# The third layer's bias leaves TensorE and ScalarE: VectorE takes a maximum with -b3, and b3 W4 is folded into W4's last row

## The chip, the cores and the metric

The kernel runs on one NeuronCore of one Trainium2 chip. The metric is the device time of one execution in microseconds (us), compared by the median of several runs.

## The reference

A graph layer over 12500 nodes and 412500 edges, sorted by destination. Every edge runs through a small network of three hidden layers; the results are summed by destination node, divided by the number of edges of the node, and added to the input.

```python
h  = jnp.maximum(_layernorm(x), 0.0)
x_j, x_i = h[src], h[dst]
msg = jnp.concatenate([x_i, x_j - x_i], axis=-1)     # 64 wide
h = relu(msg @ W1 + b1)                              # 64
h = relu(h @ W2 + b2)                                # 128
h = relu(h @ W3 + b3)                                # 64
m = h @ W4 + b4                                      # 32
s   = segment_sum(m, dst);  cnt = segment_sum(1, dst)
out = x + s / maximum(cnt, 1)
```

The fourth layer is linear, so the kernel sums the third layer's output by node first and applies W4 once per node at the end. The row of ones beside the 64 outputs gives the count, and in W4 that row holds b4.

## The kernel before

A first block (lines 246 to 589) normalises x and writes two tables to device memory: `A_tab`, the part of the first layer that depends on the destination, and `B_tab`, the part that depends on the source, 64 floats for each node. It also starts the first 14 groups of gathers (lines 284 to 286).

The main block (lines 695 to 1004) runs over 806 groups of 512 edges, four tiles of 128; two groups are a unit or pair. Each engine has its own program, in which `step(g, n, u)` is called for every g, and the engines meet in semaphores only. In step g:

- GpSimd (`gather`, line 159) starts indirect DMAs that fetch a row of `B_tab` for each of 128 edges into `B_g`: four in each group at first; from group 48 on four in even and three in odd groups, so seven in a pair. `B_g` holds 16 groups. The gather of group g + 16 waits for `idx_ready`, which ScalarE gives in step g after the first layer of group g (lines 833 to 837).
- TensorE (lines 742 to 810) does, in this order: layer 3 of group g-2 (lines 749 to 757: first a matmul over three rows that writes the bias b3, held as three bf16 parts in `b_k`, into all 256 columns of `z3`; then the four tiles of h2 by W3); the segment sums of group g-3 (lines 758 to 765); layer 2 of group g-1; layer 1 of group g (lines 775 to 790), which at line 782 waits for the gathered rows. In odd steps it ends with 18 matmuls (line 807) that look up the pair's first 128 edges in a low part of the table held on chip.
- ScalarE (lines 812 to 867) does the three ReLUs out of PSUM: `h3` of group g-2 (line 822), `h2` of g-1 (line 828), `h1` of g (line 833), and the indices.
- VectorE (lines 963 to 996) adds the segment sums into the table at an offset that it loads from memory into a register (lines 976 and 977), makes the one-hot `O` of the next group (line 983, both inputs in SBUF), `OT` (line 990, odd steps) or `S_oh` (line 995, even steps), and reduces the looked-up rows in even steps (line 969). In the steps that `slot(g)` names it also sorts the edge words (`pack`): in each of the first 24 groups, and from group 48 to 263 in every third.
- SyncE loads the table windows and the positions of the edges.

A semaphore pair around each hand-over sets the order. In TensorE's step g, `z3` may be written once `h3` of group g-3 is taken; the segment sums wait for `h3` of g-3 and for the addition of g-5.

A last block (from line 1165) multiplies the sums of each node with W4 and writes the output.

Of the kernel before, what the change touches and what calls it, by code (L numbers as in the profile page):

```python
# [6 lines left out]
def build(nc, x, src, dst, W1, b1, W2, b2, W3, b3, W4, b4, out):  # L7
    fp32, bf16, i32 = mybir.dt.float32, mybir.dt.bfloat16, mybir.dt.int32
    i16, u8 = mybir.dt.int16, mybir.dt.uint8
    ACT = mybir.ActivationFunctionType  # L10
    AX = mybir.AxisListType

    P = 128
# [3 lines left out]
    H3 = W3.shape[1]  # L17
# [13 lines left out]
    T = 4  # L31
# [42 lines left out]
    with ctx:  # L74
# [70 lines left out]
        def packed(g):  # L145

            return not isinstance(g, int) or g >= NU
# [445 lines left out]
        def unless_zero(eng, s, count):  # L593

            if not isinstance(count, int) or count > 0:
                eng.wait_ge(s, count)

        with nc.If(flag == 0):
            fast = ExitStack()
            with fast:  # L600
                def fsb(name, shape, dt=fp32):
                    return fast.enter_context(nc.sbuf_tensor(name, shape, dt))

                def fsem(name):
                    return fast.enter_context(nc.semaphore(name))
# [9 lines left out]
                h1 = fsb("h1", [2 * H1, 2, GE // 2])  # L615
                h2 = fsb("h2", [H2, 2, GE])
                h3 = fsb("h3", [P, 2, T, HX])
                word = fsb("word", [QP, S], i32)
                c_a = fsb("c_a", [QP, S])
                c_b = fsb("c_b", [QP, S])  # L620
# [19 lines left out]
                a_in = [fsem(f"a_in{v}") for v in range(UV)]  # L640
                rel_in = [fsem(f"rel_in{v}") for v in range(RR)]
                low_in = [fsem(f"low_in{v}") for v in range(RR)]
                ones_set, fixed_set, blow_in, blow_ch, bl_ready = fsem("ones_set"), fsem("fixed_set"), fsem("blow_in"), fsem("blow_ch"), fsem("bl_ready")
                o_ready, ot_ready, oh_ready = fsem("o_ready"), fsem("ot_ready"), fsem("oh_ready")
                low_mm, low_sum = fsem("low_mm"), fsem("low_sum")
# [6 lines left out]
                def live(g):  # L652
                    return not isinstance(g, int) or 0 <= g < G
# [43 lines left out]
                @fblock.sync  # L697
                def _(sp):
                    sp.dma_start(B_low[:], B_tab[0:LN, :].rearrange("(b p) d -> p b d", p=P)).then_inc(blow_in, 16)

                    def load_words(r):
                        for q0, q1 in ((0, 96), (96, QP)):
                            sp.dma_start(word[q0:q1, :], word_tab[(r * QP + q0) * S:(r * QP + q1) * S].rearrange("(q e) -> q e", e=S)).then_inc(word_in, 16)

                    load_words(0)
                    sp.wait_ge(base_set, 1)

                    def step(g, n, u):
                        v, s = u // 2, u // 2 % RR
                        if isinstance(g, int):  # L710
                            for r in range(1, RC):
                                if g == start(r)[0] - 20:
                                    sp.wait_ge(word_used, r)
                                    load_words(r)
                        if isinstance(g, int) and g == NU:
                            sp.wait_ge(back_out, 32)
                        if isinstance(g, int) and g == ST - 2:
                            sp.wait_ge(back_out, 32 * RC)

                        def rel_half(h):  # L720
                            sp.dma_start(rel_r[:, s, h * GE:(h + 1) * GE],
                                         rel_tab[bass.ds(n * S + h * GE, GE)].partition_broadcast(P)).then_inc(rel_in[s], 16)

                        if u % 2 == 0:
                            unless_zero(sp, ot_ready, n - RR + 1)
                            sp.sem_inc(turn_sp, 1)
                            first = sp.value_load(base_row[0:1, bass.ds(n, 1)], min_val=0, max_val=N - W)
                            sp.dma_start(A_w[:, v, :], A_tab[bass.ds(first * 3, KA), :]).then_inc(a_in[v], 16)
                            rel_half(0)
                        else:  # L730
                            unless_zero(sp, o_ready, g - 2 * RR + 1)
                            sp.sem_inc(turn_sp, 1)
                            rel_half(1)
                            if packed(g):
                                sp.dma_start(low_r[:, s, :], low_tab[bass.ds(n * LC, LC)].partition_broadcast(P)).then_inc(low_in[s], 16)
                    groups(sp, step)
# [4 lines left out]

                @fblock.tensor
                def _(pe):
                    pe.wait_ge(bk_in, 48)

                    def step(g, n, u):
                        h, v = u % 2, u // 2
                        r, t = slot(g)
                        if live(g - 2):
                            b = (u - 2) % 2  # L750
                            pe.wait_ge(h2_ready, g - 1)
                            unless_zero(pe, h3_ready, g - 2)
                            nc.tensor.matmul(z3, ones_b[:], b_k[:].unsqueeze(1).to_broadcast([3, T, H3]), start=True, stop=False)  # L753
                            for j in range(T):
                                last = nc.tensor.matmul(z3[:, j * H3:(j + 1) * H3], h2[:, b, j * P:(j + 1) * P], w3[:],  # L755
                                                        start=False, stop=(j == T - 1))
                            last.then_inc(z3_ready, 1)
                        if live(g - 3):
                            s, b = (u - 3) % U, (u - 3) % 2
# [53 lines left out]
                def _(act):  # L813
                    def step(g, n, u):
                        r, t = slot(g)
                        if live(g - 2):
                            b = (u - 2) % 2
                            act.wait_ge(z3_ready, g - 1)
                            if isinstance(g, int) and g == 2:
                                act.wait_ge(ones_set, 1)  # L820
                            unless_zero(act, seg_ready, g - 3)
                            nc.scalar.activation(h3[:, b, :, 0:H3], z3.rearrange("p (j d) -> p j d", j=T),  # L822
                                                 ACT.Relu).then_inc(h3_ready, 1)
                        if live(g - 1):
                            b = (u - 1) % 2
                            act.wait_ge(z2_ready, g)
# [25 lines left out]
                        if t is not None and 0 <= t - ROUND0 < len(ROUNDS):  # L852
# [9 lines left out]
                            if j1 > js:  # L862
# [1 line left out]
                                nc.scalar.activation(rel_T[:, units, c0:j1 - (2 * T - 1)],  # L864
                                                     bank[6][:, k0 * QP:(j1 - j0) * QP].rearrange("p (j q) -> p q j", q=QP)[:, q0:QP, :],
                                                     ACT.Copy).then_inc(back_cp, 1)
                    groups(act, step, after=2)

                @fblock.vector
                def _(dve):  # L870
                    nc.vector.memset(h3[:], 1.0).then_inc(ones_set, 1)
                    for c, t in ((slice(0, c0[1]), down), (slice(c0[1], c0[2]), up), (slice(c0[2], c0[3]), blk_col)):
                        nc.vector.tensor_copy(fixed[:, c], t[:]).then_inc(fixed_set, 1)
                    nc.vector.tensor_copy(w_p, w_col[:]).then_inc(fixed_set, 1)
# [87 lines left out]

                    def step(g, n, u):
                        h, v = u % 2, u // 2
                        if h == 0 and packed(g) and live(g):

                            dve.wait_ge(low_mm, lows(n))
                            dve.wait_ge(z1_ready, g + 2 - U)
                            nc.vector.tensor_reduce(B_g[:, u + 1, T - 1, :], low_ps.rearrange("p (k d) -> p d k", k=3), AX.X, ALU.add).then_inc(low_sum, 1)  # L969
# [287 lines left out]
```

## Time and profile before

| | |
|---|---|
| median of 3 runs | 3772.8 us (3764.96 to 3776.29) |
| the profiled execution | 3775.41 us |
| its span, first to last instruction | 3773.7 us |
| mean granted TensorE clock | 0.955 of 2.4 GHz |
| busy: TensorE matmul, weight load | 3376.7 us (89%), 2619.2 us (69%) |
| busy: VectorE | 2187.9 us (58%) |
| busy: ScalarE | 1387.9 us (37%) |
| busy: GpSimd | 2821.2 us (75%) |

The rows give the time in which instructions of the program ran on an engine. Register, branch, semaphore and DMA-issuing work of an engine's sequencer does not count as busy, so an engine can be taken up fully at a busy share below 100%; how long it sat between two instructions, and what ended that, is in the views of the waits and of single lines.

### The profile page before, as it was taken

Reading aid. Unit: us, or ns where it says so; the run is one execution under the profiler, and the core shown is the slowest. Engines: PE = TensorE matmul, PEld = TensorE weight load, DVE = VectorE, ACT = ScalarE, POOL = GpSimd, SP = SyncE. Lnnn points to the kernel's source line nnn. Section 1 sums busy time; section 2 is a strip of 40 time slices with the busy share of each in tenths; the row PEclk is TensorE's granted clock in tenths of the full one; section 3 lists DMA queues with packets and bytes.
Section 4 is the critical chain, followed back from the end, with each engine's and each line's share of the span. In section 5 each row is a group of like instructions: output and inputs, shape, how many; then the busy total and the mean of one; then the engine's idle time right before and its main releaser. Section 6 shows DMA issues by size and latency. Waiting matters only on the chain. (4 is left out here: it accounts for less than half of the span.)

```text
span 3773.7 us, 98070 instructions
## 1 busy us (share of the span) xinstructions
PE 3376.7 (89%) x32513; PEld 2619.2 (69%) x32513; DVE 2187.9 (58%) x3210; ACT 1387.9 (37%) x3292; POOL 2821.2 (75%) x2882
## 2 busy tenths in 40 slices
PE   3699899898999899999999999999999999999998
PEld 3577677676777677676677766777676766777777
DVE  7655775776677555555555555455555555555552
ACT  3243334333333333333333333343333333333334
POOL 5777777777777777777777777777777777777773
PEclk9879999999999999999999999999999999999996
DMA  6322222222222222222222222222222222222221
GB/s 174 80 50 48 44 50 49 46 45 49 48 46 44 48 49 47 46 47 46 47 47 46 46 47 46 45 48 47 46 47 47 46 46 47 46 47 46 47 46 26
DMA packets 330304, 189.89 MB, mean 50 GB/s; under 512 B 174168, under 2 KB 280993, under 8 KB 329877
## 3 DMA queue, kind: packets, MB, share of 16 engines
q0 software_dynamic: 91104, 93.41, 13.8%
q1 hardware_dynamic: 238139, 93.68, 10.8%
q8 instruction: 104, 1.70, 0.2%
q14 instruction: 73, 0.60, 0.1%
q10 hardware_dynamic: 884, 0.50, 0.0%
HBM read 172.29 MB, written 11.77 MB: 49 GB/s over the span
## 5 line engine op out<-in xcount | busy, mean ns | idle before, releaser
L164 POOL DMA_INDIRECT B_g<-B_tab,idx x2845 | 2798.8, 984 | 872.7 <-issue 771.3
L995 DVE TENSOR_TENSOR S_oh<-low_r,bank 128x2304 bf16<-128x2304 int16 x379 | 964.9, 2546 | 0.3
L755 PE MATMUL bank<-w,h 128*128 128x64 f32 x6448 | 919.0, 287 | 0.0
L755 PEld LDWEIGHTS bank<-w,h 128*128 128x128 f32 x6448 | 806.8, 197 | 99.6 <-issue 6.7
L969 DVE TENSOR_REDUCE B_g<-bank 128x64 f32<-128x192 f32 x379 | 135.3, 357 | 1139.0 <-PE bank L807 1133.3
L787 PE MATMUL bank<-ident,B_g 128*64 128x128 f32 x6448 | 548.6, 294 | 269.6 <-DMA B_g<-B_tab,idx 259.8
L828 ACT ACTIVATE h<-bank,b2c 128x512 f32<-128x512 f32 x806 | 553.7, 687 | 612.7 <-PE bank L772 612.0
L822 ACT ACTIVATE h<-bank 128x256 f32<-128x256 f32 x806 | 309.1, 383 | 1235.7 <-PE bank L755 1231.8
L807 PE MATMUL bank<-B_l,S_oh 128*128 128x192 bf16 x6822 | 663.7, 255 | 5.3 <-ACT src_T L860 2.7
L787 PEld LDWEIGHTS bank<-ident,B_g 128*64 128x64 f32 x6448 | 369.5, 143 | 377.8 <-DMA B_g<-B_tab,idx 353.1
L807 PEld LDWEIGHTS bank<-B_l,S_oh 128*128 128x128 bf16 x6822 | 573.5, 101 | 79.9 <-issue 76.0
L772 PE MATMUL bank<-h,w 64*128 64x256 f32 x3224 | 587.1, 442 | 0.6 <-ACT h L833 0.6
L833 ACT ACTIVATE h<-bank,b1c 128x256 f32<-128x256 f32 x806 | 381.5, 473 | 472.2 <-PE bank L787 470.2
L763 PE MATMUL bank<-O,h 128*65 128x42 f32 x6448 | 514.4, 232 | 6.0 <-DVE big L977 6.0
L990 DVE TENSOR_TENSOR OT<-rel_r,bank 126x1024 bf16<-126x1024 uint8 x403 | 486.9, 1208 | 6.8 <-DMA rel_r<-rel_tab 6.7
L763 PEld LDWEIGHTS bank<-O,h 128*65 128x65 f32 x6448 | 462.0, 144 | 7.0 <-ACT h L822 6.1
L977 DVE TENSOR_TENSOR big<-bank,big 65x42 f32 x806 | 156.7, 194 | 343.7 <-issue 232.6
L780 PEld LDWEIGHTS bank<-OT,A_w 126*64 126x64 bf16 x1612 | 89.4, 108 | 308.3 <-issue 231.0
L772 PEld LDWEIGHTS bank<-h,w 64*128 64x128 f32 x3224 | 251.1, 191 | 41.4 <-ACT h L833 1.0
L780 PE MATMUL bank<-OT,A_w 126*64 126x256 bf16 x1612 | 247.7, 304 | 29.5 <-DVE OT L990 29.4
L983 DVE TENSOR_TENSOR O<-rel_T,iota_w 128x168 f32<-128x168 f32 x806 | 261.4, 324 | 1.8 <-ACT rel_T L864 1.2
L753 PE MATMUL bank<-b_k,ones_b 3*128 3x256 bf16 x806 | 227.6, 282 | 15.9 <-ACT h L828 2.0
(131 smaller groups left out, 840.4 us busy)
## 6 DMA issues: line engine op xcount, KB each, us to landing
rel_r<-rel_tab SPq DMA_DIRECT2D x806, 64.0 KB
B_g<-B_tab,idx POOLq DMA_INDIRECT x2845
low_r<-low_tab SPq DMA_DIRECT2D x379, 32.0 KB
A_w<-A_tab SPq DMA_DIRECT2D x403, 15.8 KB
big<-zeros SPq DMA_DIRECT2D x5, 634.8 KB
A_tab<-A_p SPq DMA_DIRECT2D x2, 1008.0 KB
out_dram<-o_sb SPq DMA_DIRECT2D x10, 156.2 KB
big<-in_src SPq DMA_DIRECT2D x4, 384.0 KB
```

Source lines behind the costliest of these rows:

```text
L164: nc.gpsimd.indirect_dma_start(out=B_g[:, u, j, :], out_offset=None, in_=B_tab[:, :], in_offset=bass.IndirectOffsetOnAxis(ap=idx[:, u, j:j ...
L755: last = nc.tensor.matmul(z3[:, j * H3:(j + 1) * H3], h2[:, b, j * P:(j + 1) * P], w3[:], start=False, stop=(j == T - 1))
L763: last = nc.tensor.matmul(seg[b], h3[:, b, j, :], O[:, s, j, :], start=(j == 0), stop=(j == T - 1))
L772: last = nc.tensor.matmul(z2[:, f, :], w2[rows, :], h1[rows, b, :], start=True, stop=True, tile_position=(f * H1, 0))
L780: nc.tensor.matmul(z1[f * H1:(f + 1) * H1, :], A_w[:, v, :], OT[:, v % 2, h * GE + f * HE:h * GE + (f + 1) * HE], start=True, stop=False, ...
L787: last = nc.tensor.matmul(z1[f * H1:(f + 1) * H1, j * P:(j + 1) * P], B_g[:, u, f * 2 + j, :], ident[:], start=False, stop=(j == 1), tile_ ...
L807: last = nc.tensor.matmul(low_ps, S_oh[:, (v + 1) % 2, k, :], B_l[:, k, :, :].rearrange("p k d -> p (k d)"), start=(k == 0), stop=(k == LB ...
L822: nc.scalar.activation(h3[:, b, :, 0:H3], z3.rearrange("p (j d) -> p j d", j=T), ACT.Relu).then_inc(h3_ready, 1)
L828: nc.scalar.activation(h2[:, b, :].rearrange("p (f e) -> p f e", f=2), z2, ACT.Relu, bias=b2c[:]).then_inc(h2_ready, 1)
L833: nc.scalar.activation(h1[:, b, :], z1, ACT.Relu, bias=b1c[:]).then_inc(h1_ready, 1)
L990: nc.vector.tensor_tensor(OT[:, w % 2, :], rel_r[0:KA, w % RR, :], w_p.to_broadcast([KA, S]), ALU.is_equal).then_inc(ot_ready, 1)
L995: nc.vector.tensor_tensor(S_oh[:, w % 2, :, :], low_r[:, w % RR, :].unsqueeze(1).to_broadcast([P, LB, LC]), blk_p.unsqueeze(2).to_broadcas ...
```

## The change

VectorE makes `h3` in place of ScalarE. It takes the maximum of `z3`, which now has no bias in it, and -b3. As relu(z + b3) = max(z, -b3) + b3, what is missing in every edge is the constant b3, and in the sum of a node it is the count times b3. So b3 W4 is added once to W4's last row, which is multiplied with the count. The bias matmul of each group goes away. In VectorE's `step` the new instruction stands first.

```diff
+                b3_x = fsb("b3_x", [H3, HX])
+                b3_b = fsb("b3_b", [P, H3])
...
@@ sync, before load_words(0)
+                    sp.dma_start(b3_b[:], b3.partition_broadcast(P)).then_inc(b3_in, 16)
+                    sp.wait_ge(b3_zero, 1)
+                    sp.dma_start(b3_x[:, H3:HX], b3.rearrange("(d o) -> d o", o=1)).then_inc(b3_in, 16)
@@ tensor
-                    pe.wait_ge(bk_in, 48)
+                    pe.wait_ge(b3_in, 32)
+                    nc.tensor.matmul(bank[6][0:HX, 256:256 + DO], b3_x[:], w4[0:H3, 0:DO], start=True, stop=True).then_inc(fold_mm, 1)
+                    pe.wait_ge(fold_done, 1)
...
-                            nc.tensor.matmul(z3, ones_b[:], b_k[:].unsqueeze(1).to_broadcast([3, T, H3]), start=True, stop=False)
                             for j in range(T):
                                 last = nc.tensor.matmul(z3[:, j * H3:(j + 1) * H3], h2[:, b, j * P:(j + 1) * P], w3[:],
-                                                        start=False, stop=(j == T - 1))
+                                                        start=(j == 0), stop=(j == T - 1))
@@ scalar, step
-                        if live(g - 2):
-                            b = (u - 2) % 2
-                            act.wait_ge(z3_ready, g - 1)
-                            if isinstance(g, int) and g == 2:
-                                act.wait_ge(ones_set, 1)
-                            unless_zero(act, seg_ready, g - 3)
-                            nc.scalar.activation(h3[:, b, :, 0:H3], z3.rearrange("p (j d) -> p j d", j=T),
-                                                 ACT.Relu).then_inc(h3_ready, 1)
@@ vector, ahead of the groups
+                    nc.vector.memset(b3_x[:], 0.0).then_inc(b3_zero, 1)
+                    dve.wait_ge(b3_in, 32)
+                    nc.vector.tensor_scalar(b3_b[:], b3_b[:], -1.0, None, ALU.mult).then_inc(b3_neg, 1)
+                    dve.wait_ge(fold_mm, 1)
+                    nc.vector.tensor_tensor(w4[:, 0:DO], bank[6][0:HX, 256:256 + DO], w4[:, 0:DO], ALU.add).then_inc(fold_done, 1)
+                    dve.wait_ge(b3_neg, 1)
@@ vector, step, first in it
+                        if live(g - 2):
+                            b = (u - 2) % 2
+                            dve.wait_ge(z3_ready, g - 1)
+                            if isinstance(g, int) and g == 2:
+                                dve.wait_ge(ones_set, 1)
+                            unless_zero(dve, seg_ready, g - 3)
+                            nc.vector.tensor_tensor(h3[:, b, :, 0:H3], z3.rearrange("p (j d) -> p j d", j=T),
+                                                    b3_b[:].unsqueeze(1).to_broadcast([P, T, H3]), ALU.max).then_inc(h3_ready, 1)
```

## Rows read from the trace of the kernel before

**Rows 1.** The page: busy time of each engine, share of the span, instructions.
```profile
PE 3376.7 (89%) x32513; PEld 2619.2 (69%) x32513; DVE 2187.9 (58%) x3210; ACT 1387.9 (37%) x3292; POOL 2821.2 (75%) x2882
```

**Rows 2.** Line 164 alone: ns min/median/max, first and last start; idle before it, times.
```profile
L164 POOL DMA_INDIRECT B_g<-B_tab,idx x2845: 940/944/4157, 42.9 to 3707.4; - x190
...
  DMA B_tab<-B_tail: 6.0, 1
```

**Rows 3.** Waits of GpSimd: in total, times, longest one.
```profile
POOL B_g L164 <- issue: 771.3, 2531, 0.3
POOL B_g L164 <- ACT idx L156: 95.1, 312, 0.3
```

**Rows 4.** Three stretches: length, busy PE, PEld, DVE, ACT, POOL (instructions), granted clock, DMA.
```profile
154.00:186.00 32.00, 31.97 (x185) 24.48 (x184) 25.45 (x41) 9.27 (x22) 25.38 (x22) 0.50 0.19 38
1404.00:3600.00 2196.00, 2017.57 (x19946) 1551.53 (x19947) 1191.55 (x1746) 815.45 (x1994) 1664.52 (x1745) 0.99 0.24 47
324.00:1404.00 1080.00, 980.91 (x9361) 764.88 (x9359) 740.33 (x1058) 394.06 (x955) 831.03 (x818) 0.93 0.23 47
```

**Rows 5.** The page's groups: line, engine, operation, count; busy us, mean ns; idle before.
```profile
L787 PE MATMUL bank<-ident,B_g 128*64 128x128 f32 x6448 | 548.6, 294 | 269.6 <-DMA B_g<-B_tab,idx 259.8
...
L822 ACT ACTIVATE h<-bank 128x256 f32<-128x256 f32 x806 | 309.1, 383 | 1235.7 <-PE bank L755 1231.8
...
L753 PE MATMUL bank<-b_k,ones_b 3*128 3x256 bf16 x806 | 227.6, 282 | 15.9 <-ACT h L828 2.0
```

**Rows 6.** Timeline, a pair of the later part: start us, length us, engine, line.
```profile
1745.14 0.28 PE L753 MATMUL bank<-b_k,ones_b 3*128 3x256 bf16 x1
1745.33 0.36 DVE L969 TENSOR_REDUCE B_g<-bank 128x64 f32<-128x192 f32 x1 [3.27 <-PE bank L807]
...
1745.35 1.11 PE L755 MATMUL bank<-w,h 128*128 128x64 f32 x8
...
1746.32 0.20 DVE L977 TENSOR_TENSOR big<-bank,big 65x42 f32 x1 [0.63 <-issue]
1746.46 0.33 DVE L983 TENSOR_TENSOR O<-rel_T,iota_w 128x168 f32<-128x168 f32 x1
...
1746.71 2.55 DVE L995 TENSOR_TENSOR S_oh<-low_r,bank 128x2304 bf16<-128x2304 int16 x1
...
1747.93 0.66 PE L787 MATMUL bank<-ident,B_g 128*64 128x128 f32 x8 [0.16 <-DMA B_g<-B_tab,idx]
1747.99 0.95 POOL L164 DMA_INDIRECT B_g<-B_tab,idx  x1 [0.30 <-issue]
...
1748.52 0.28 PE L753 MATMUL bank<-b_k,ones_b 3*128 3x256 bf16 x1
...
1749.18 0.19 DVE L977 TENSOR_TENSOR big<-bank,big 65x42 f32 x1
1749.24 1.18 POOL L164 DMA_INDIRECT B_g<-B_tab,idx  x1 [0.30 <-ACT idx L156]
1749.29 0.32 DVE L983 TENSOR_TENSOR O<-rel_T,iota_w 128x168 f32<-128x168 f32 x1
...
1752.51 1.66 PE L807 MATMUL bank<-B_l,S_oh 128*128 128x192 bf16 x18
```

**Rows 7.** Timeline, another pair: a gather beside the addition of line 977.
```profile
1740.50 0.19 DVE L977 TENSOR_TENSOR big<-bank,big 65x42 f32 x1
1740.51 0.95 POOL L164 DMA_INDIRECT B_g<-B_tab,idx  x1 [0.31 <-ACT idx L156]
```

**Rows 8.** Waits of VectorE between 324 and 1404 us: in total, times, longest.
```profile
DVE B_g L969 <- PE bank L807: 256.1, 81, 10.9
```

**Rows 9.** Timeline, start of the main block, its first index, and the gather after it.
```profile
112.67 0.42 SPq L699 DMA_DIRECT2D B_low<-B_tab  x1
...
123.80 0.20 ACT L156 ACTIVATE idx<-src_T 128x4 int32<-128x4 int32 x1
...
140.25 1.72 POOL L164 DMA_INDIRECT B_g<-B_tab,idx  x1 [0.30 <-issue]
```

More of the change, by code:

```diff
@@ L642, in build @@
                 low_in = [fsem(f"low_in{v}") for v in range(RR)]
+                b3_in, b3_zero, b3_neg, fold_mm, fold_done = fsem("b3_in"), fsem("b3_zero"), fsem("b3_neg"), fsem("fold_mm"), fsem("fold_done")
                 ones_set, fixed_set, blow_in, blow_ch, bl_ready = fsem("ones_set"), fsem("fixed_set"), fsem("blow_in"), fsem("blow_ch"), fsem("bl_ready")
@@ L866, in step @@
                                                      ACT.Copy).then_inc(back_cp, 1)
-                    groups(act, step, after=2)
+                    groups(act, step, after=1)
                 @fblock.vector
```

## Prediction, made before the changed kernel was run

> **What bounds the kernel now.** I read the busy shares first [rows 1]. TensorE leads with 89%, which tempts one to credit every matmul removed; GpSimd shows only 75%. The second view is GpSimd's one line of importance [rows 2]. Its 2845 gathers run from 42.9 to 3707.4 us, and 6.0 us of idle time lie ahead of the first. The view of the waits has the rest: 771.3 + 95.1 = 866.4 us in 2531 + 312 = 2843 gaps, 0.305 us each, and none was longer than 0.3 us as the view rounds it [rows 3]. So 0.305 us is what one gather costs beside its 0.944 us, and not a wait: not even the gaps that the index from ScalarE ended are longer. From 42.9 us to 3707.4 + 0.94 = 3708.3 us GpSimd never stood still. TensorE did: the group with the longest waits for the gathered rows is line 787, 259.8 us [rows 5].
>
> The third view compares two stretches [rows 4]. From 1404 to 3600 us there are 1745 gathers, 249 pairs, 8.81 us each; TensorE is busy 2017.57 / 249 = 8.09 us of each. From 324 to 1404 us there are 818 gathers, 117 pairs, 9.24 us each, and the pairs are longer although nothing but the gathers' own time grew: 831.03 / 818 = 1.016 us against 1664.52 / 1745 = 0.954 us. The kernel is a queue of gathers with a start of 42.9 us and an end of 3773.7 - 3708.3 = 65.4 us; 42.9 + 3665.4 + 65.4 = 3773.7. Without any lengthening the stream would take 2845 x (0.944 + 0.305) = 3553 us, so 112 us are gathers that ran longer than the median: 1664.52 - 1745 x 0.944 = 17 us from 1404 to 3600, 831.03 - 818 x 0.944 = 59 us from 324 to 1404, 36 us ahead of it.
>
> **What lengthens a gather.** In the worked pair one gather takes 1.18 us and not 0.95: it starts at 1749.24, 0.05 us ahead of O (line 983), ends at 1750.42, and O ended at 1749.61 [rows 6]. The other O of the pair, 1746.46 to 1746.79, covers the start of the gather at 1746.75 by 0.04 us only and the next one, at 1747.99, takes 0.95 us: no delay. A gather seems to need something in its first 0.1 us that O, with both inputs in SBUF, holds. An addition with one input in PSUM does not hold it: the gather at 1740.51 starts inside line 977 and takes 0.95 us [rows 7]. The new maximum has the form of line 977, z3 in PSUM and -b3 in SBUF, so I give it no effect on the gathers; the bound above is that of O, 0.24 us a hit.
> The Trainium skill (SBUF — State Buffer, Who interferes with whom) says that a VectorE instruction with at most one SBUF input outside the two-port modes does not contend with GpSimd; rows 7 agree. The same section says that a tensor_tensor takes only the shared read side while descriptor generation needs the write side, by which O would not delay a gather at all; row 1749.24 speaks against that. By it the phase of O, below, would be worth nothing and the time would be the no-change case.
>
> **Part by part.**
> The bias matmul goes: 806 x 0.282 = 227.6 us of TensorE's busy time [rows 5]; by the starts of lines 753 and 755, 1745.35 - 1745.14 = 0.21 us each, 169 us [rows 6]. Ahead of line 787 TensorE then simply waits longer, as the rows land no earlier. On the path it is worth nothing between 42.9 and 3708.3 us. What it would cost if that cover were gone is the other way round: TensorE's 8.09 us a pair become 8.09 - 2 x 0.28 = 7.53 us.
>
> h3 leaves ScalarE: 309.1 us of an engine at 37%, which waits 1231.8 us for exactly this step [rows 1, 5]. ScalarE's next work (h2, h1, the index) has no need of h3. Nothing.
>
> h3 on VectorE, 256 columns. Nearest rows: 42 columns 0.20 us, 168 columns 0.33, 192 columns 0.36, 2304 columns 2.55 [rows 6], about 1.1 ns a column on top of 0.15; 256 columns are 0.43 us. Bounds: 0.36, the reduce, and 0.5. 806 x 0.43 = 347 us more on an engine that is busy 740.33 of 1080 us in the harder stretch [rows 4], or 6.3 of 9.24 us a pair, and that stands 256.1 us, 2.2 us a pair, waiting for TensorE at line 969 [rows 8]. 0.86 us a pair fit in.
>
> The new wait is the important part. The maximum stands first in VectorE's step, so behind its wait for z3 queue the reduce, the register load, the addition, O and OT or S_oh. In the worked pair the reduce starts at 1745.33; in future z3 ends at 1745.14 + 1.11 = 1746.25 and everything behind shifts by about 1 us. Who waits for it: OT and S_oh are wanted one step later. S_oh would end near 1750.3 (below) and the 18 matmuls of the odd step begin at 1752.51 [rows 6]; slack 2 us. A `pack` of some 3.4 us in an even step fills VectorE for 0.43 + 0.36 + 0.6 + 0.2 + 0.3 + 2.5 + 3.4 = 7.8 us from z3's end; the maximum of the next step comes 1.1 + 7.8 = 8.9 us after the pair's start, ahead of the 9.24 us at which TensorE writes z3 again. A miss by a microsecond there is taken up in the two steps without `pack`.
> And TensorE itself may be late without delaying a gather: a gather waits only for an index given 16 groups, some 70 us, ahead. The smallest reserve that I found is at the start: the index for group 16 was ready at 123.80 + 0.20 = 124.0 and its gather began at 140.25, 16 us [rows 9].
>
> The start: two small DMA issues on SyncE ahead of `load_words` at 0.42 us each [rows 9], their landing behind the load of B_low, a matmul and two small VectorE instructions in a chain. By the issues 0.9 us, by the whole chain of two landings perhaps 4 us, before TensorE's first step. Both ends are under the 16 us of reserve: nothing on the path. The tail: after the last gather three bias matmuls go, 3 x 0.28, at half clock up to 3 x 0.56 us, and the last h3 costs 0.05 us more and stands ahead of an addition: -1 us, between -1.7 and +1.
>
> **Where O falls against the gathers.** This is what can still move the time, up or down, as the pattern repeats pair by pair: TensorE's step is set by the landing of the last gather, VectorE's by TensorE. A gather is hit if O begins between some 0.2 us ahead of it (O's 0.33 us less the first 0.1) and some 0.06 behind it. Even step: maximum at 1746.28, addition 0.99 us after the sequencer passes (1746.32 - 1745.33), about 1747.3, O 0.14 later at 1747.45 to 1747.8; the gather at 1747.99 just escapes. Odd step: S_oh runs from 1747.7 to 1750.25, then the maximum, addition 0.33 later at 1750.5, O at 1750.63. The gather of 1749.24 is no longer hit, so the next begins at 1750.49: O comes 0.14 us behind it, with a hit zone up to 0.06. The distance is 0.08 us, while the landings vary by 0.1. So now and then it is hit, at up to 0.24 us a hit. Before, 17 us / 249 = 0.07 us a pair. I take 0.05 to 0.06 us after: -3 us in 1404 to 3600, nothing elsewhere.
>
> **Sum.** 3775.4 - 3 - 1 = 3771.4 us against the profiled execution's own 3775.4; that lies 2.6 us above the median, so 3769 us for the median.
>
> **The rivals.**
> *Clear phase.* O keeps clear of the gathers: the 17 us go, with perhaps 8 of the 59 us of the stretch before (most of those stand beside the long instructions of `pack`): 3772.8 - 1 - 25 = 3747 us at best, 3757 in the middle. For it: the even O has 0.2 us of room. Against: the odd one has 0.08.
> *Hit in every pair (slower).* O of the odd step starts within 0.06 us of a gather's start. Price up to 0.24 us a pair, in 249 pairs and the two thirds of 117 without `pack`: 327 x 0.24 = 78 us, less what is there now, 20: +58, 3831 us; with a mean hit of 0.14 us +26, 3799 us. It decides from 0.08 us: if the maximum takes 0.36 and not 0.43 us, or S_oh begins 0.1 us earlier.
> *TensorE loses its clock (slower).* From 154 to 186 us the clock stood at 0.50 of 2.4 GHz, that is 1.2 GHz, and 185 matmuls at 31 a group are 6 steps of 5.4 us; a pair takes over 10.7 us there against 8.81 [rows 4]. TensorE's busy share falls from 8.09 / 8.81 = 92% to 85%. If the clock were low in half of the later pairs TensorE would become the bound, a pair (7.5 + 13) / 2 = 10.2 us, +1.4 x 249 = +350 us: 4120 us. Against it: a TensorE that is late works without gaps, and in the first stretch the clock of 0.93 cost no gather its turn [rows 3, 4].
> The Trainium skill (TensorE: Matmul & The Clock Gate, HAM oscillation — how this bites in real kernels) says that waits for DMA between bursts of matmuls bring the half clock back; the granted 0.99 over 2196 us with waits in nearly every pair does not yet show it.
> *TensorE is the bound after all.* Then 169 us go, 3604 us. Rows 2 and 3 leave little room.
> *VectorE's order costs more than the reserve.* With `pack` in each of the first 24 groups and 1 us more a step the lag grows by 24 us, over the 16 at group 16; GpSimd would stand for up to 10 us: 3780 us.
>
> **Chances.** Forecast, phase mixed as now, 3763 to 3778: 0.40. Clear phase, 3745 to 3765: 0.31. Hit in every pair, 3785 to 3831: 0.18. VectorE's order, 3775 to 3785: 0.05. Clock: 0.03. TensorE the bound: 0.03. 0.3% is about what a measurement of this kernel can tell, 3761.5 to 3784.1 us. Faster: most of the clear phase, 0.28, a little of the forecast, 0.03, and TensorE's 0.03: 0.34. Slower: 0.17 of the hits, 0.03, 0.02: 0.22. Same: 0.44. The range leaves out the upper half of the hits, the clock, TensorE's case and the lowest of the clear phase: 3750 to 3805 us.
>
> **What would show it.** Gathers from about 43 to about 3705 us with no gap over 0.31 us; line 787 waiting for them some 170 us longer than its 259.8; a maximum of 0.43 us; line 969's wait shorter; the gathers' mean time, 0.954 and 1.016 us in the two stretches, the only term that may move, a few ns lower or higher. It is wrong if a gather's gap exceeds 0.31 us, if gathers beside the maximum are long, or if the granted clock falls well under 0.95.

## The result, and the profile after

The changed kernel takes 3756.15 us (median of 5 runs, 3751.46 to 3760.28) against 3774.39 us of the kernel before on the same chip: ratio 0.9942, with a 95% interval of 0.9924 to 0.9959. It is faster by 0.6%. The forecast was 3769 us, a change too small to measure, and a faster kernel had 0.34; the time lies in the case called the clear phase (3745 to 3765 us, 3757 in the middle, chance 0.31).

The profiled execution has a span of 3749.7 us. First the busy time of the engines, to be held against [rows 1]:

```profile
PE 3228.6 (86%) x31709; PEld 2627.6 (70%) x31709; DVE 2478.7 (66%) x4019; ACT 1077.6 (29%) x2486; POOL 2800.0 (75%) x2882
```

TensorE lost 148 us of busy time, ScalarE 310, and VectorE gained 291. The span lost 24 us. None of the three differences is the gain; GpSimd's is near it. The gathers alone (name, count, ns min/median/max, first and last start), the groups of lines (busy us, mean ns, idle before), and the waits of GpSimd answer to [rows 2, 3, 5]:

```profile
L164 POOL DMA_INDIRECT B_g<-B_tab,idx x2845: 940/944/4153, 43.8 to 3687.2; - x190
```

```profile
L164 POOL DMA_INDIRECT B_g<-B_tab,idx x2845 | 2777.6, 976 | 873.4 <-issue 854.3 <-ACT idx L156 12.2 <-DMA B_tab<-B_tail 6.6
...
L762 PE MATMUL bank<-w,h 128*128 128x64 f32 x6448 | 909.3, 287 | 57.3 <-DVE h L976 30.2 <-ACT h L827 2.4 <-issue 0.2
...
L794 PE MATMUL bank<-ident,B_g 128*64 128x128 f32 x6448 | 563.9, 300 | 354.0 <-DMA B_g<-B_tab,idx 352.3
...
L976 DVE TENSOR_TENSOR h<-bank,b_b 128x256 f32<-128x256 f32 x806 | 339.4, 421 | 946.1 <-PE bank L762 943.7
```

```profile
POOL B_g L164 <- issue: 854.3, 2803, 0.3
...
POOL B_g L164 <- ACT idx L156: 12.2, 40, 0.3
```

The same row of the kernel before, for its busy time:

```profile
L164 POOL DMA_INDIRECT B_g<-B_tab,idx x2845 | 2798.8, 984 | 872.7 <-issue 771.3 <-ACT idx L156 95.1 <-DMA B_tab<-B_tail 6.0
```

GpSimd again never stands still between its first and last gather, and no gap exceeds 0.31 us. So the span is the sum of four terms. Before: start 42.9, gathers 2798.8, gaps 872.7 - 6.0 = 866.7, end 65.4. After: start 43.8, gathers 2777.6, gaps 854.3 + 12.2 + 0.3 = 866.8, end 3749.7 - 3688.1 = 61.5 (with rounding). The differences are +0.9, -21.2, +0.1 and -3.9 us, together -24 us. Most of the gain is that gathers take less long: 2798.8 - 2845 x 0.944 = 113 us above their median before, 92 us after. The stretches of [rows 4] say where:

```profile
154.00:186.00 32.00, 32.00 (x193) 25.32 (x191) 28.71 (x49) 8.25 (x20) 25.45 (x22) 1.00 0.18 39
1404.00:3600.00 2196.00, 1926.28 (x19525) 1562.69 (x19524) 1374.38 (x2254) 624.46 (x1501) 1661.75 (x1754) 0.95 0.24 47
324.00:1404.00 1080.00, 948.59 (x9219) 772.37 (x9220) 831.07 (x1301) 308.33 (x731) 829.17 (x824) 0.90 0.24 47
```

From 1404 to 3600 us the excess over the median is 1661.75 - 1754 x 0.944 = 6 us, after 17; from 324 to 1404 us it is 829.17 - 824 x 0.944 = 51 us, after 59. TensorE waits longer at the gathered rows, 352.3 us for 259.8. It also has a lower granted clock, 0.95 for 0.99 in the later stretch, and that costs nothing there.

A piece of the later part (start us, length us, engine, line) shows the three meetings of VectorE and a gather:

```profile
1744.07 0.42 DVE L976 TENSOR_TENSOR h<-bank,b_b 128x256 f32<-128x256 f32 x1
...
1744.36 0.94 POOL L164 DMA_INDIRECT B_g<-B_tab,idx  x1 [0.30 <-issue]
1744.40 0.19 DVE L990 TENSOR_TENSOR big<-bank,big 65x42 f32 x1
1744.51 0.32 DVE L996 TENSOR_TENSOR O<-rel_T,iota_w 128x168 f32<-128x168 f32 x1
...
1751.69 0.32 DVE L996 TENSOR_TENSOR O<-rel_T,iota_w 128x168 f32<-128x168 f32 x1
1751.85 0.97 POOL L164 DMA_INDIRECT B_g<-B_tab,idx  x1 [0.30 <-issue]
```

The gather at 1744.36 starts inside the maximum and takes 0.94 us: z3 in PSUM does not disturb it. O at 1744.51 comes 0.15 us behind and does not either. O of 1751.69 ends at 1752.01, and the gather at 1751.85 takes 0.97 us, 0.03 us more: only what O keeps beyond the gather's first 0.13 us is lost. In [rows 6] the hit cost 0.24 us.

The traces hold to this closely. In the kernel before, between 1404 and 3600 us, some 150 gathers run over by more than 0.02 us, and in each of them the end of O lies 0.117 to 0.131 us behind the gather's start plus its delay. So the delays can be told apart. Those that end with O make 19 us in that stretch before and 7 us after, which is the whole of its gain. From 324 to 1404 us they make 12.5 us before and 10.2 after; the rest of the 8 us gained there lies at gathers beside OT and the sorting.

### The profile page after: what moved, and what is told of

Read it like the earlier page. It is cut to its first block and busy times, and to the rows that moved or that the text cites. A ratio compares the mean times of both kernels' runs of the same rounds, so it can differ in the third digit from the quotient of the medians.

```text
span 3749.7 us, 96358 instructions
## 1 busy us (share of the span) xinstructions
PE 3228.6 (86%) x31709; PEld 2627.6 (70%) x31709; DVE 2478.7 (66%) x4019; ACT 1077.6 (29%) x2486; POOL 2800.0 (75%) x2882
## 3 DMA queue, kind: packets, MB, share of 16 engines
q0 software_dynamic: 91104, 93.41, 13.8%
## 5 line engine op out<-in xcount | busy, mean ns | idle before, releaser
L164 POOL DMA_INDIRECT B_g<-B_tab,idx x2845 | 2777.6, 976 | 873.4 <-issue 854.3
L976 DVE TENSOR_TENSOR h<-bank,b_b 128x256 f32<-128x256 f32 x806 | 339.4, 421 | 946.1 <-PE bank L762 943.7
L762 PE MATMUL bank<-w,h 128*128 128x64 f32 x6448 | 909.3, 287 | 57.3 <-DVE h L976 30.2
L762 PEld LDWEIGHTS bank<-w,h 128*128 128x128 f32 x6448 | 827.5, 201 | 157.3 <-ACT h L827 90.3
L794 PE MATMUL bank<-ident,B_g 128*64 128x128 f32 x6448 | 563.9, 300 | 354.0 <-DMA B_g<-B_tab,idx 352.3
L814 PE MATMUL bank<-B_l,S_oh 128*128 128x192 bf16 x6822 | 713.6, 266 | 7.0 <-ACT src_T L859 2.7
L794 PEld LDWEIGHTS bank<-ident,B_g 128*64 128x64 f32 x6448 | 395.0, 148 | 431.4 <-DMA B_g<-B_tab,idx 404.3
L814 PEld LDWEIGHTS bank<-B_l,S_oh 128*128 128x128 bf16 x6822 | 615.6, 106 | 94.6 <-issue 82.4
L779 PE MATMUL bank<-h,w 64*128 64x256 f32 x3224 | 599.5, 451 | 0.6 <-ACT h L832 0.6
L156 ACT ACTIVATE idx<-src_T 128x3 int32 (+3 forms) x790 | 154.1, 195 | 0.0
```

What stands on the lines that cost most here:

```text
L164: nc.gpsimd.indirect_dma_start(out=B_g[:, u, j, :], out_offset=None, in_=B_tab[:, :], in_offset=bass.IndirectOffsetOnAxis(ap=idx[:, u, j:j ...
L779: last = nc.tensor.matmul(z2[:, f, :], w2[rows, :], h1[rows, b, :], start=True, stop=True, tile_position=(f * H1, 0))
L794: last = nc.tensor.matmul(z1[f * H1:(f + 1) * H1, j * P:(j + 1) * P], B_g[:, u, f * 2 + j, :], ident[:], start=False, stop=(j == 1), tile_ ...
L814: last = nc.tensor.matmul(low_ps, S_oh[:, (v + 1) % 2, k, :], B_l[:, k, :, :].rearrange("p k d -> p (k d)"), start=(k == 0), stop=(k == LB ...
L976: nc.vector.tensor_tensor(h3[:, b, :, 0:H3], z3.rearrange("p (j d) -> p j d", j=T), b3_b[:].unsqueeze(1).to_broadcast([P, T, H3]), ALU.max ...
```

## The experiments

All times are medians; each ratio is to the kernel before on the same chip (3776 to 3778 us in the three groups). Theory 1: gathers set the time, O lengthens some of them, and the change moved O. Theory 2: the gain came from TensorE's shorter step. Theory 3: it came from ScalarE's relief. Theory 4: VectorE's load costs time. "Above" is the gathers' time over 0.944 us each, worked out from the rows of the stretches as above. The last three columns come from one profiled execution of each kernel, and executions of one kernel differ by 4 to 25 us, so a difference of a few us between two rows says little by itself.

| kernel | us | ratio (95% interval) | gathers us | above, 324 to 1404 | above, 1404 to 3600 |
|---|---|---|---|---|---|
| before | 3774 to 3778 | 1 | 2798.8 | 59 | 17 |
| after | 3756.15 | 0.9942 (0.9924 to 0.9959) | 2777.6 | 51 | 6 |
| e1 | 3727.02 | 0.9868 (0.9853 to 0.9883) | 2748.0 | 33 | -1 |
| e2 | 3738.22 | 0.9901 (0.9886 to 0.9916) | 2763.2 | 45 | -2 |
| e3 | 3780.87 | 1.0009 (0.9999 to 1.0018) | 2802.7 | 61 | 20 |
| e4 | 3751.00 | 0.9937 (0.9924 to 0.9951) | 2770.6 | 44 | 7 |
| e7 | 3760.01 | 0.9951 (0.9932 to 0.9969) | 2786.6 | 51 | 17 |
| e8 | 3749.28 | 0.9926 (0.9908 to 0.9944) | 2775.0 | 49 | 5 |
| e9 | 3793.44 | 1.0038 (1.0023 to 1.0052) | 2816.6 | 69 | 24 |
| e10 | 3757.20 | 0.9938 (0.9918 to 0.9959) | 2787.6 | 60 | 4 |
| e11 | 3740.45 | 0.9900 (0.9881 to 0.9918) | 2761.7 | 41 | -2 |
| e12 | 3734.68 | 0.9880 (0.9858 to 0.9902) | 2756.0 | 40 | -2 |

In each of these the span less the gathers' time is between 971 and 978 us (before 3773.7 - 2798.8 = 974.9, e1 3725.8 - 2748.0 = 977.8, e9 3788.4 - 2816.6 = 971.8). One number, the gathers' busy time, carries the differences between kernels with very different work on TensorE and VectorE.

**e1, O's positions in PSUM, in the kernel before.**

```diff
+                iota_p = fixed[:, c0[3] + 1:c0[3] + 1 + W]
...
+                    nc.vector.tensor_copy(iota_p, iota_w[:, 0, :]).then_inc(fixed_set, 1)
-                    dve.wait_ge(fixed_set, 4)
+                    dve.wait_ge(fixed_set, 5)
...
-                                                    iota_w[:], ALU.is_equal).then_inc(o_ready, 1)
+                                                    iota_p.unsqueeze(1).to_broadcast([P, T, W]), ALU.is_equal).then_inc(o_ready, 1)
```

> The kernel before, with one change: O is made from positions held in PSUM, so its instruction has one input in SBUF and one in PSUM. Theory 1 (gathers lengthened by O): the hits vanish. In the trace of the kernel before some 242 gathers that O held up add 33 us, 20 of them between 1404 and 3600 us; expected 3774 - 33 = 3741 us, mean gather 0.944 to 0.946 us between 1404 and 3600. Theory 2 (the gain of the change came from TensorE's 0.2 us a group): no change here, 3774 us. Theory 3 (it came from ScalarE's relief): no change here either.

3727.02 us, 49 us less than the kernel before and 29 less than the changed one. Its rows, the gathers and then the later stretch:

```profile
L164 POOL DMA_INDIRECT B_g<-B_tab,idx x2845 | 2748.0, 966 | 872.9 <-issue 796.4 <-ACT idx L156 70.1 <-DMA B_tab<-B_tail 6.1
```

```profile
1404.00:3600.00 2196.00, 2017.05 (x20084) 1546.43 (x20082) 1197.02 (x1758) 821.68 (x2008) 1659.72 (x1759) 1.00 0.25 47
```

1659.72 / 1759 = 0.9436 us: in the later stretch no gather is held up. O takes about the same time (0.322 us for 0.327) and still meets gathers. Of the O that start 0.06 to 0.18 us ahead of a gather, 83 in the kernel before, each one lengthened its gather; in e1 there are 88 of these, and none did. Only where one input lies has changed. That shows that O lengthened the gathers, and that this is time of the kernel. The gain is larger than expected, as the stretch with the sorting lost 26 us, and the delays that end with O had made only 12.5 us there. The other half came from gathers beside OT and the sorting, which now fall elsewhere; it is not shown to be a price of O.

**e2, the same in the changed kernel.**

> The changed kernel with the same edit. Its trace still has 165 gathers held up by O, 26 us. Theory 1: 3756 - 26 = 3730 us, some 10 us below the first run, whose tail runs at half clock and whose sorting steps are placed otherwise; the distance between the two kernels shrinks from 18 to 10 us. Theories 2 and 3: 3756 us, and the distance stays at 18 us.

3738.22 us, 18 us under the changed kernel, with 0.9431 us a gather in the later stretch (1659.86 / 1760). O is again without effect there. But the order of the two kernels turns: with O out of the way the changed one is 11 us slower than e1, and the row of the sorting stretch has it, 45 us above and not 33. So the change by itself costs a little in that stretch; I come back to it.

**e3, the kernel before without the bias matmul.** b3 is left out of the result.

```diff
-                            nc.tensor.matmul(z3, ones_b[:], b_k[:].unsqueeze(1).to_broadcast([3, T, H3]), start=True, stop=False)
...
-                                                        start=False, stop=(j == T - 1))
+                                                        start=(j == 0), stop=(j == T - 1))
```

> The kernel before without the bias matmul of layer 3; ScalarE still does the ReLU. b3 is left out of the result. Theory 1: TensorE waits longer for the rows, and O keeps its place, as that hangs on the landing of the gathers and on the 18 matmuls; 3774 us, within 8. Theory 2: the whole gain is here, 3756 us or less. Theory 3: no change, 3774 us.

3780.87 us, ratio 1.0009 with an interval from 0.9999 to 1.0018. TensorE's busy time in the later stretch falls by 150 us from [rows 4], and the gathers do not notice:

```profile
1404.00:3600.00 2196.00, 1867.59 (x19429) 1497.61 (x19428) 1191.24 (x1745) 815.54 (x1994) 1665.14 (x1743) 0.99 0.25 47
```

Theory 2 falls: the part of the change that takes most of TensorE's work away is worth nothing alone.

**e4, the changed kernel with the bias matmul back.** The first line of e3's diff with its sign turned, and `start=False`; b3 is counted twice.

> The changed kernel with the bias matmul back ahead of layer 3; b3 is counted twice in the result. Theory 1: z3 ends 0.2 us later and O with it, so the number of hits changes a little; gathers still set the time, 3756 us within 12. Theory 2: the gain is lost, 3774 us. Theory 3: 3756 us.

3751.00 us, no slower than the changed kernel. With e3 this settles it from both sides. Theory 3 falls by other rows: e1 leaves ScalarE all its work and is faster than the changed kernel, and in neither kernel did the wait for an index make a gap longer than 0.3 us [rows 3].

**e5 and e6, one gather in seven left out,** in the kernel before and in the changed one.

```diff
-            return T - 1 if u % 2 == 1 and packed(g) else T
+            return T - 1 if u % 2 == 0 or packed(g) else T
...
-                                                        B_g[:, u, f * 2 + j, :], ident[:],
+                                                        B_g[:, u, min(f * 2 + j, (T if h else T - 1) - 1), :], ident[:],
```

> The kernel before with one gather in seven left out: even groups fetch three tiles and use the third twice, so 403 of 2845 gathers go and the result is another. Theory 1: the gathers need 2442 x 1.28 = 3126 us plus 108, so 3235 us if they still set the time; but TensorE was busy 8.09 us of each pair and becomes the bound: 403 x 8.05 + 110 + 65 = 3420 us. Theory 2 (TensorE was the bound all along): 3774 us, or little less.

> The changed kernel with the same gathers left out. Theory 1: here TensorE's 0.2 us a group, hidden in the full kernel, come to light: 403 x 7.65 + 175 = 3260 us, 120 to 170 us under the kernel before with six gathers, if VectorE's longer chain leaves room for it. If VectorE's order is the next bound the distance is smaller. Theory 2: 3756 us, 18 us under the other.

3363.99 and 3266.16 us (ratios 0.8897 and 0.8647), a distance of 98 us where it was 18. e6 came as expected, e5 56 us below its 3420 us. The gathers' start and end and GpSimd's longest waits, first of e5, then of e6:

```profile
L164 POOL DMA_INDIRECT B_g<-B_tab,idx x2442: 939/947/4158, 42.9 to 3253.1; - x188
```

```profile
POOL o_sb L1224 <- DVE o_sb L1215: 103.4, 10, 73.2
POOL B_g L164 <- ACT idx L156: 72.5, 202, 2.0
```

```profile
L164 POOL DMA_INDIRECT B_g<-B_tab,idx x2442: 941/947/4150, 44.6 to 3195.5; - x188
```

```profile
PE bank L762 <- DVE h L976: 68.5, 53, 2.4
```

In e5 gathers wait up to 2.0 us for an index, and the rest of the kernel lags: from the last gather to the end it takes 3369.6 - 3254.0 = 116 us, against 65 in the kernel before. There TensorE is the bound, and the 0.2 us a group count: it is busy for 98% of the time at full clock. A pair takes 6 x 1796 / 1407 = 7.66 us and not the 8.05 expected.

```profile
1404.00:3200.00 1796.00, 1765.70 (x18436) 1403.91 (x18436) 1102.15 (x1615) 746.12 (x1844) 1336.54 (x1407) 1.00 0.25 49
```

In e6 the end is 3257.8 - 3196.4 = 61 us. The gain of TensorE is real and was hidden. It is 98 and not 169 us: in e6 the gathers bind again in the later part (1429 gathers in the 1796 us from 1404 to 3200, 6 x 1796 / 1429 = 7.54 us a pair against 6 x 1.25), and TensorE waits 68.5 us for the maximum:

```profile
1404.00:3200.00 1796.00, 1742.30 (x19054) 1445.86 (x19053) 1327.74 (x2198) 604.80 (x1451) 1357.01 (x1429) 1.00 0.27 50
```

**e7, O ahead of the addition in odd steps, in the kernel before.** Only the order of two instructions changes.

> The kernel before, in odd steps of VectorE with O made ahead of the addition and not behind it, so 0.11 us earlier; the work is the same. Theory 1: in the trace of before O of the even groups mostly begins 0.08 to 0.14 us behind a gather's start, just out of its way; moved by 0.11 us it is hit: hits of the even groups from 1404 to 3600 us go from 15 to 30 us, 3774 + 15 = 3789 us. Theories 2 and 3: 3774 us.

3760.01 us, ratio 0.9951: a miss in size and sign. The later stretch has the same 17 us above as before. O did move, but so did the limit from which it is harmless (e7's timeline):

```profile
1415.78 0.94 POOL L164 DMA_INDIRECT B_g<-B_tab,idx  x1 [0.30 <-issue]
1415.79 0.35 DVE L975 TENSOR_TENSOR O<-rel_T,iota_w 128x168 f32<-128x168 f32 x1
```

Here O starts 0.01 us behind the gather, the gather takes its 0.94 us, and O is the one that is longer, 0.35 for 0.32 us. In [rows 6] O started 0.05 us behind a gather and cost it 0.24 us. What stands ahead of O differs: there the addition, whose last 0.08 us it overlaps, here S_oh. But that alone does not decide it. In an even step of the kernel before, O stands behind an addition too, starts with the gather, and waits itself:

```profile
1588.58 0.20 DVE L977 TENSOR_TENSOR big<-bank,big 65x42 f32 x1 [0.73 <-issue]
1588.73 0.37 DVE L983 TENSOR_TENSOR O<-rel_T,iota_w 128x168 f32<-128x168 f32 x1
```

```profile
1588.73 0.94 POOL L164 DMA_INDIRECT B_g<-B_tab,idx  x1 [0.30 <-issue]
```

In odd steps of the kernel before O delays a gather when it starts up to 0.06 us behind it, in e7's odd steps only when it starts at least 0.03 us ahead. So the edit moved O and the limit by about the same 0.1 us. What sets the limit does not stand in the recorded starts and stays open. The gain of e7 lies in the sorting stretch (51 for 59) and at the end of the kernel (61.3 us after the last gather for 65.4); it was not aimed at, and I have no cause shown for the first part.

**e8, the maximum done twice in the changed kernel.**

```diff
+                            nc.vector.tensor_tensor(h3_x[:, b, :, :], z3.rearrange("p (j d) -> p j d", j=T),
+                                                    b3_b[:].unsqueeze(1).to_broadcast([P, T, H3]), ALU.max)
                             nc.vector.tensor_tensor(h3[:, b, :, 0:H3], z3.rearrange("p (j d) -> p j d", j=T),
```

> The changed kernel with the maximum done twice in each step, once more into a tile that nobody reads, ahead of the real one. Theory 1: an instruction with z3 in PSUM doesn't hold up a gather and VectorE has room, so only the place of O moves, by 0.4 us: 3756 us within 12. Theory 4 (VectorE's load counts): up to 806 x 0.35 = 280 us more, 4030 us.

3749.28 us. VectorE's busy time rises from 2478.7 to 2729.7 us, and the 251 us are free; theory 4 falls.

**e9, a small copy out of PSUM ahead of O in even steps of the kernel before.**

```diff
+                            if h == 0:
+                                nc.vector.tensor_copy(seg_x[:, u // 2 % 2, :], fixed[0:HX, 0:W])
                             nc.vector.tensor_tensor(O[:, s, :, :],
```

> The kernel before with a copy of 65 x 42 values out of PSUM ahead of O in even steps of VectorE, into a tile that nobody reads. Theory 1: O of the odd groups comes 0.12 to 0.2 us later there. In the trace of before most of these begin 0.2 to 0.4 us ahead of a gather and are over in time; moved, more of them hold it up, 15 to 21 us and not 5 to 6 between 1404 and 3600 us, so the gathers' time above the median goes from 18.5 us to about 30 there, 3774 + 12 = 3786 us. Theories 2 and 3: 3774 us.

3793.44 us against 3778.01, ratio 1.0038 (1.0023 to 1.0052). An instruction that nobody waits for, on an engine busy for 58% of the time, costs 15 us, and the gathers' busy time has them: 2816.6 for 2798.8 us. Direction and size are as theory 1 has them. The division is not: 6 us lie in the later stretch and not 12, 10 in the sorting stretch.

**e10, the maximum behind O in the changed kernel.** The block of eight lines moves behind O.

> The changed kernel with the maximum moved behind O in VectorE's step, ahead of OT or S_oh. All work of the change stays. Theory 1: O is back at its place of before; from 1404 to 3600 us the gathers lose some 18 us again and not 6, 3756 + 12 = 3768 us. Theory 2: 3756 us, as TensorE has the same work. Theory 3: 3756 us, as ScalarE has.

3757.20 us: a miss. The timeline of a pair (VectorE and GpSimd) says why:

```profile
1738.33 0.34 DVE L988 TENSOR_TENSOR O<-rel_T,iota_w 128x168 f32<-128x168 f32 x1
...
1738.58 0.42 DVE L997 TENSOR_TENSOR h<-bank,b_b 128x256 f32<-128x256 f32 x1
...
1738.91 2.54 DVE L1008 TENSOR_TENSOR S_oh<-low_r,bank 128x2304 bf16<-128x2304 int16 x1
...
1741.09 0.95 POOL L164 DMA_INDIRECT B_g<-B_tab,idx  x1 [0.30 <-ACT idx L156]
...
1741.48 0.32 DVE L988 TENSOR_TENSOR O<-rel_T,iota_w 128x168 f32<-128x168 f32 x1
```

Only the O of the even step is back at its old place. The maximum now stands ahead of S_oh, so the next O starts 3.15 us after the first and not 2.83 as in [rows 6], 0.39 us behind the gather's start and not 0.05. It is clear of it, and 4 us remain in the later stretch. The mechanism holds, my reading of what the edit would move did not.

**e11 and e12.** e10 with e1's edit, and e4 with e1's edit (b3 counted twice).

> The same with O's positions in PSUM as in e1. Theory 1: without hits by O the place of O is of no account, and the time is that of e1 or e2, 3727 to 3738 us; nearer to e1 if the sorting steps, whose instructions fall as in the kernel before, make the 11 us between these two. Theory 2: 3738 us as e2.

> e4 with O's positions in PSUM: the maximum first in the step and the bias matmul back, b3 counted twice in the result. Theory 1: no hits by O, 3727 to 3738 us; near 3738 as e2 if VectorE's order makes the distance of e1 and e2, near 3727 if TensorE's pace does.

3740.45 (2 us over its range) and 3734.68 us. The place of the maximum, which had moved O, and the bias matmul are now of little account: e2, e11 and e12 are within 6 us, with nothing above the median in the later stretch. All three have 40 to 45 us above in the sorting stretch against e1's 33. They share the maximum on VectorE, and not its place. Whether TensorE's pace has a part is not settled, as the interval of e12 overlaps those of e1 and e2. Which instructions of the sorting then meet gathers that they missed in e1 was not tried, and stays open.

The fastest is e1, and not the change with it: the kernel before with one operand moved.

## Why the prediction was right or wrong

**The bound.** Gathers from 43.8 to 3688.1 us without a gap over 0.31 us: right, and e3, e4, e5 and e6 show it from four sides. The nothing that the bias matmul was to bring is nothing (e3, 1.0009); for ScalarE's relief the waits of GpSimd say it. One of the signs that it named came out smaller: TensorE waits 352.3 - 259.8 = 92.5 us longer for the rows, and not 170. It is busy only 148 us less and not 228, as it runs longer at 1.2 GHz, and it waits 57.3 us ahead of layer 3 (line 762), where the kernel before waited 15.9.

**The maximum.** 0.43 us were estimated, 0.421 us measured. It was given no effect on a gather, by its likeness to line 977; the gather at 1744.36 and e8 show none.
By the section Who interferes with whom of SBUF — State Buffer in the Trainium skill, a VectorE instruction with at most one input in SBUF, outside the two-port modes, does not contend with GpSimd, and here the runs agree: e1 turns O into such an instruction, and its gathers take 0.9436 us. The section's other sentence, marked there as inferred, that a tensor_tensor with two inputs in SBUF spares the descriptor generation, does not hold for these gathers. The delays that end with O make some 35 us in the kernel before; e1 gained 49, part of it elsewhere.

**The new wait.** VectorE's wait for z3 delayed nobody on the path. TensorE did wait 30.2 us for the maximum at line 762, which kept no gather waiting. VectorE's idle time between 324 and 1404 us was 187.6 us at the maximum for 256.1 at the reduce [rows 8]:

```profile
DVE h L976 <- PE bank L762: 187.6, 93, 6.8
```

**The start.** 0.9 to 4 us were given. The SyncE issues and the chain behind them:

```profile
114.61 1.71 SPq L708 DMA_DIRECT2D b_b<-in_L_gnn_b  x1
...
116.36 0.55 SPq L710 DMA_DIRECT2D b_x<-in_L_gnn_b  x1
...
120.56 0.20 DVE L873 TENSOR_SCALAR b_b<-b_b 128x64 f32<-128x64 f32 x1 [5.95 <-DMA b_x<-in_L_gnn_b]
```

The two issues took 1.71 and 0.55 us and not 0.42 each, and VectorE stands for 5.95 us. The first index comes at 126.4 us for 123.80 in [rows 9], 2.6 us later; 1.5 of these lie ahead of the new issues already (B_low's starts at 114.14 and not at 112.67). The reserve of 16 us takes that up, and no gap of the gathers shows it.

**The clock.** TensorE's granted clock fell, as the rival had it, but from 0.99 to 0.95 in the later stretch and from 0.93 to 0.90 in the one before it, not to one half; from 154 to 186 us it rose from 0.50 to 1.00. The gathers are what TensorE waits for, so between the first and the last of them the clock costs nothing; e8 has 0.93 in the later stretch and is no slower. Each fall to 1.2 GHz in that stretch, 11 before and 46 after, stands in or just behind a wait for gathered rows, as here:

```profile
1542.75 0.95 PE L794 MATMUL bank<-ident,B_g 128*64 128x128 f32 x8 [1.15 <-DMA B_g<-B_tab,idx]
```

```profile
1543.00:1546.00 3.00, 3.00 (x23) 2.54 (x20) 0.00 (x0) 0.56 (x2) 2.39 (x3) 0.50 0.18 34
```

The Trainium skill's rule in TensorE: Matmul & The Clock Gate (HAM oscillation — how this bites in real kernels), that waits for DMA between bursts bring the half clock back, is seen here, and it was to be seen in the kernel before, where the prediction did not find it. The sum of the waits is not the measure: in the later stretch e3 waits 325.8 us for gathered rows and the changed kernel 253.9, and e3 keeps 0.99.

**The step that failed** is the last term of the sum: "I take 0.05 to 0.06 us after: -3 us in 1404 to 3600, nothing elsewhere." Measured were 6 us / 251 pairs = 0.024 us a pair, so -11 us there, and -8 us in the stretch before it, of which some 2 us are O's. The mechanism was right and the term was mis-sized. I had put O of the odd step 0.14 us behind a gather, 0.08 us from harm, and had let the landings carry it over that edge now and then. In the trace O does not keep that place: it falls 0.15 us behind a gather at 1744.51 and 0.16 us ahead of one at 1751.69. If O fell anywhere in the 1.25 us between two gathers, a hit would come in 0.2 of 1.25 us (its 0.33 less the first 0.13) at 0.1 us on average, for two O 0.03 us a pair; 0.024 us were measured. The 0.07 us of before are twice that: the kernel before stood in a bad place. Of its 499 O between 1404 and 3600 us 117 start 0.08 to 0.14 us behind a gather, at the edge of harm; of the 501 in the changed kernel only 37 do. It is the maximum on VectorE that moves them away, and not TensorE's pace: e3, with the bias matmul gone and no maximum, has 131 of 498 there and 20 us above, while e4, e8 and e10, all with the maximum, have 4 to 7 us. By which waits the maximum does it is not shown.

**The end** was put at -1 us and is -3.9 us, between the last gather and the end of the span. The last block's first matmul, in the kernel before and in the changed one:

```profile
3725.86 1.44 PE L1201 MATMUL bank<-w,part 65*125 65x33 f32 x6 [4.80 <-ACT part L1190]
```

```profile
3694.29 1.11 PE L762 MATMUL bank<-w,h 128*128 128x64 f32 x8 [0.79 <-ACT h L827]
...
3701.90 2.49 PE L1214 MATMUL bank<-w,part 65*125 65x33 f32 x11 [4.30 <-ACT part L1203]
```

It starts 17.5 us after the last gather there and 13.8 us here. In the last group of the changed kernel layer 3's eight matmuls still took 1.11 us, as at full clock in [rows 6]. Behind the last gather no gather covers TensorE, and there its clock is time of the kernel. Over these stretches the granted clock was 0.51 in the kernel before and 0.81 in the changed one. In the other kernels the length goes with it too: 19.6 us at 0.50 (e1), 17.1 at 0.58 (e3), 15.1 at 0.66 (e8), 13.5 at 0.80 (e7, e9). e1 has nothing of the change and the longest end, e7 and e9 have nothing of it and the shortest. So these 4 us go with the clock behind the last gather, and not with the work that went; the prediction took the half clock into its bounds but not a change of the clock.

So the chances were placed on the right mechanism and the larger one on the wrong case of it: "phase mixed as now" had 0.40, the clear phase 0.31, and its middle of 3757 us is a microsecond from the result. That closeness is in part luck. O is not clear of the gathers, as that case has it, but scattered, and 6 of the 17 us remain; some 5 us of the gain lie at gathers beside OT and the sorting and 4 us at the end, neither by O.

## What to carry to other kernels

Where one engine issues a stream of indirect gathers back to back, its busy share says little (75% here); look for gaps that never grow, and then treat every instruction of the other engines as free until it lengthens a gather. Look at which instructions do: here a small comparison with both inputs in SBUF cost about 1% of the kernel, and moving 42 columns of one operand to PSUM gave more than twice what the change gave. A change that moves the phase of two engines can move such a cost either way, so a gain of half a per cent should be looked for in the stream's own durations before it is credited to the work that was saved.

## What was not expected of the hardware

Which of the two waits is not settled by the recorded starts: an O that starts 0.01 us behind a gather waits itself in e7, with S_oh ahead of it (0.35 us for 0.32, gather 0.94); one that starts 0.05 us behind makes the gather wait in [rows 6], with the addition ahead of it (gather 1.18 us); and one that starts with the gather waits itself at 1588.73, with the addition ahead of it too (0.37 us for 0.33). Where the gather waits, it loses what O keeps beyond its first 0.13 us, to within 0.01 us in 150 cases. And a copy of 65 x 42 values on an engine with 40% idle time cost 15 us (e9), while a maximum of 128 x 256 values more cost none (e8).
